# Two small reorderings in a pipelined attention: a copy two maxima further on, a transpose behind a weighing

## The edit

VectorE copies the finished rows of pair P-2 out after maximum 7 of pair P instead of after maximum 5, for P even (2, 4, 6); for P odd it stays at 5. TensorE transposes the next pair's maximum behind the weighing of the same chunk instead of ahead of it, when the running pair is odd (1, 3, 5); for even pairs it stays where it was.

```diff
         MASKS_FIRST, MASKS_LATER = 3, [1, 3, 5, 7]
         AHEAD = 2
+
+        SAVE_AT = [7, 5]
         ORDER = "wkabr"
...
                         next_a(n > 1)
                         pass_b_head(L, p, c)
                         next_a(n > 2)
-                        if c == BCH - 2 and p + 1 < PAIRS:
+                        if c == BCH - 2 and p + 1 < PAIRS and p % 2 == 0:
                             max_rows(L, p + 1)
                         if p + 1 == PAIRS and c >= 3:
                             combine(L, range(4 * (c - 3), min(4 * (c - 2), H - 2)))
                         k = BCH * p + c
                         if k and k % 2 == 0:
                             weigh(L, (k - 2, k - 1))
+                        if c == BCH - 2 and p + 1 < PAIRS and p % 2:
+                            max_rows(L, p + 1)
                         if k == BCH * PAIRS - 1:
                             weigh(L, (k - 1,))
...
                     for a in range(AHEAD if p >= 2 else 0, ACH):
                         maxima(L, p, a)
-                        if a == 5 and p >= 2:
+                        if p >= 2 and a == SAVE_AT[p % 2]:
                             save(L, p - 2)
                     negate(L, p)
```

## The computation

```python
def _L0_xattn_ref(hidden_states, encoder_hidden_states, attention_mask, Wq, bq, Wk, bk, Wv, bv, Wo, bo):
    # N = 64 rows, T = 6272 keys, C = 128, H = 16 heads of D = 8
    q = (hidden_states @ Wq.T + bq).reshape(B, N, H, D).transpose(0, 2, 1, 3)
    k = (encoder_hidden_states @ Wk.T + bk).reshape(B, T, H, D).transpose(0, 2, 1, 3)
    v = (encoder_hidden_states @ Wv.T + bv).reshape(B, T, H, D).transpose(0, 2, 1, 3)
    scores = jnp.einsum('bhnd,bhtd->bhnt', q, k) * scale + attention_mask[:, None, :, :]
    attn = jax.nn.softmax(scores, axis=-1)
    out = jnp.einsum('bhnt,bhtd->bhnd', attn, v)
    out = out.transpose(0, 2, 1, 3).reshape(B, N, C)
    return out @ Wo.T + bo
# layer 1: the same with where(mask, -inf, scores)
x = x + _L0_xattn_ref(_layernorm(x), ctx_1024, mask_BxSxS2_ff0, ...)
x = x + _L0_attn_ref(_layernorm(x), ...)
x = x + _L0_ffn_ref(_layernorm(x), ...)
x = x + _L1_xattn_ref(_layernorm(x), ctx_1024, ctx_1024, mask_SxS2_bk1, ...)
x = x + _L1_attn_ref(_layernorm(x), ...)
x = x + _L1_ffn_ref(_layernorm(x), ...)
```

## Baseline

| | before |
|---|---|
| measured, median of 3 (lowest, highest) | 381.33 us (381.19, 383.32) |
| the profiled execution: time, span | 382.45 us, 380.7 us |
| TensorE matmul busy (PE) | 324.2 us, 85% |
| VectorE busy (DVE) | 246.2 us, 65% |
| ScalarE busy (ACT) | 221.0 us, 58% |
| GpSimd busy (POOL) | 83.2 us, 22% |
| share of PE in the chain that ended last | 60% |
| share of DVE in it | 18% |

### Its profile

One profiled execution on the slowest core, in us unless ns is written; L12 is line 12 of the kernel. 1 busy time (PEld: TensorE's weight loads), 2 busy tenths in 40 slices (PEclk: granted clock), 3 DMA queues, 4 the chain that ended last, 5 costly groups with the idle time before them and its releaser, 6 DMA issues.

```text
span 380.7 us, 9775 instructions
## 1 busy us (share of the span) xinstructions
PE 324.2 (85%) x3913; PEld 231.4 (61%) x3913; DVE 246.2 (65%) x813; ACT 221.0 (58%) x324; POOL 83.2 (22%) x71
## 2 busy tenths in 40 slices
PE   2968977599999999988788799999999897966883
PEld 1436935477778777753367566776776775445662
DVE  5657387277788684544345798887878305896276
ACT  1346627278978889667553377898888970300000
POOL 5059350000000010990100594000001000300300
PEclk9989999699999999999899999999999998899698
DMA  6999599554525303214538823544630000000000
GB/s 240 332 321 269 158 267 314 123 129 100 105 56 129 76 3 87 75 38 145 163 110 208 155 57 74 113 110 91 130 75 2 2 3 2 0 1 2 0 2 3
DMA packets 18973, 40.60 MB, mean 107 GB/s; under 512 B 2608, under 2 KB 13872, under 8 KB 18800
## 3 DMA queue, kind: packets, MB, share of 16 engines
q1 hardware_dynamic: 18928, 39.98, 40.6%
HBM read 30.31 MB, written 9.67 MB: 105 GB/s over the span
## 4 chain that ended last, share of the span: by engine, by line
PE 60%; DVE 18%; DMA 8%; issue 6%; ACT 4%; SPq 2%; POOL 0%; DVEq 0%; ACTq 0%; POOLq 0%
PE outb L751 13%; PE bank L677 10%; PE wide L694 9%; DMA keys<-key_parts 5%; PE wide L596 4%; DMA key_parts<-kparts 3%; DVE junk L1165 3%; PE wide L718 2%; PE wide L719 2%; PE wide L580 2%; PE wide L599 2%; PE wide L721 2%; PE wide L614 2%; ACT probs L1043 2%; SPq L411 2%
## 5 line engine op out<-in xcount | busy, mean ns | idle before, releaser
L1043 ACT ACTIVATE probs<-wide 128x896 f32<-128x896 f32 x112 | 101.7, 908 | 38.4 <-PE wide L694 37.2
L694 PE MATMUL wide<-qstack,keys 99*128 99x128 bf16 x784 | 100.0, 220 | 0.4 <-DVE qstack L1187 0.4
L677 PE MATMUL bank<-keys,qstack 96*128 96x448 bf16 x224 | 80.7, 360 | 12.2 <-DMA keys<-key_parts 5.7
L1165 DVE CUSTOM_DVE_ANT_0 junk<-bank,mask 128x448 bf16<-128x448 f32 x112 | 66.4, 623 | 24.1 <-PE bank L677 22.4
L1030 ACT ACTIVATE wide<-seed 128x512 f32<-128x512 f32 (+1 forms) x112 | 67.2, 601 | 12.5 <-PE wide L736 9.1
L694 PEld LDWEIGHTS wide<-qstack,keys 99*128 99x128 bf16 x784 | 66.7, 98 | 12.5 <-issue 2.1
L1165 DVE CUSTOM_DVE_ANT_0 junk<-bank,mask_hm 128x448 bf16<-128x448 f32 x112 | 64.1, 621 | 11.0 <-PE bank L677 10.7
L751 PE MATMUL outb<-probs,vpair 128*18 128x128 f32 x1568 | 59.6, 274 | 1.3 <-ACT probs L1043 1.2
L751 PEld LDWEIGHTS outb<-probs,vpair 128*18 128x18 f32 x1568 | 43.3, 97 | 7.9 <-issue 1.7
L511 POOL COPY vpair<-values 128x784 f32<-128x784 f32 x16 | 13.5, 841 | 157.0 <-PE outb L751 138.3
L677 PEld LDWEIGHTS bank<-keys,qstack 96*128 96x128 bf16 x224 | 21.7, 97 | 30.6 <-DVE cmax L1165 13.8
(11 more groups left out here) (282 smaller groups left out, 435.3 us busy)
## 6 DMA issues: line engine op xcount, KB each, us to landing
key_parts<-kparts SPq DMA_DIRECT2D x14, 336.0 KB, 2.8
keys<-key_parts SPq DMA_DIRECT2D x14, 336.0 KB, 4.7
keys<-key_parts SPq DMA_DIRECT2D x16, 252.0 KB, 3.8
keys<-key_parts SPq DMA_DIRECT2D x14, 224.0 KB, 5.0
ctxT<-in_ctxT SPq DMA_DIRECT2D x3, 896.0 KB, 7.5
key_parts<-keys SPq DMA_DIRECT2D x8, 336.0 KB, 4.5
keys<-key_parts SPq DMA_DIRECT2D x16, 168.0 KB, 3.9
w<-in_weights SPq DMA_DIRECT2D x1, 2504.0 KB, 17.3
```

Of the source, the lines that this page charges most:

```text
L677: mm(bank[a % 2][:, 0:AW], qstack[0:QK, p, :], keys[kb][0:QK, a * AW:(a + 1) * AW], start=True, stop=True).then_inc(a_scored, 1)
L694: return mm(wide[n % 2][:, 128 * i:128 * i + 128], keys[g % KEY_BUFS][0:QKM, t], qstack[0:QKM, p, :], start=start, stop=stop, skip_group_c ...
L1043: A(probs[n % PROB_BUFS][:, :], wide[n % 2][:, 0:BW], ACT.Exp).then_inc(exped, 1)
L1165: V.tensor_tensor_reduce(out=junk[:, a % 2, :], in0=bank[a % 2][:, 0:AW], in1=m[:, a * AW:(a + 1) * AW], scale=1.0, scalar=-3e38, op0=ALU. ...
```

## Expected

The prediction took TensorE to set the pace in the two cross attentions. Gains of 3.4 and 2.8 us, at most 6.2, less 1.2 for ScalarE, left 5.0: 381.3 - 5.0 = 376.3 us, range 374.6 to 379.4.

## On the chip

Run time went down by 1.2%.

| | before | after |
|---|---|---|
| first measurement, median (lowest, highest) | 381.97 us (381.19, 383.32), 4 executions | 378.60 us (376.31, 381.98), 4 executions |
| ratio after / before, 95% interval | | 0.9876 (0.983 to 0.9921) |
| the profiled execution: time, span | 382.45 us, 380.7 us | 380.80 us, 379.0 us |
| PE busy | 324.2 us | 324.2 us |
| DVE busy | 246.2 us | 247.1 us |

The ratio stands for 4.7 us less (3.0 to 6.5 us): 381.97 x 0.0124. The two medians lie 3.4 us apart.

A forecast was written before the change was run, and what follows sets the result against it.

The forecast's parts named there:

- The copy held up TensorE, and the wait went to the end: Both cross attentions, pairs 2, 4 and 6: copying rows out two maxima later returns 0.57 us at six places, 3.4 us.
- The transpose behind the weighing: Odd pairs: TensorE's 0.48 us wait for VectorE's five small steps goes, some 0.47 us at six places, 2.8 us.
- the weighing covers the wait: Odd pairs: the weighing, about 1 us on TensorE, covers its 0.48 us wait for VectorE's five small steps.
- The deduction of 1.2 us for ScalarE: Second layer: ScalarE needs about 1.5 us a chunk at a rhythm of some 1.65, so 1.2 us may be lost.
- the second part: Odd pairs, next pair's maximum transposed behind the weighing: 0.47 us at each of six places, 2.8 us.
- The way to a slower kernel: Later copies delay VectorE's maxima; score matmuls wait 0.2 us more at a dozen places and more, giving 383.5 us.

## Review

### Why the prediction was right in outcome and wrong in two of its terms

The forecast was 376.3 us, 5.0 us less than before, in a range of 374.6 to 379.4 us. Measured was a median of 378.6 us, and a ratio of 0.9876 (0.983 to 0.9921), which is 4.7 us less. That is a gain of 1.2%, on the side of 1% that I held likelier, though the interval begins at 0.8%. The main cause of the gain is the copy of the finished rows two maxima later, alone worth 3.5 of the 4.4 us that the traces give; the late transpose adds about 1 us. These sums are taken from distances between two copies of finished rows that lie two pairs apart, over which the granted clock was 1.00: 24.70 us before and 23.96 us after in the first attention, 23.43 and 22.72 us in the second, with three such places in each.

- **The copy held up TensorE, and the wait went to the end: right.** VectorE stood in front of the copy until TensorE had weighed, and TensorE then waited for the maximum behind the copy. I priced it at 0.57 us at each of six places, as the weight load's idle time of 0.78 us less the usual 0.21 us. With the copy moved and nothing else changed, two pairs (one such place) took 24.13 us instead of 24.70 us in the first attention and 22.84 us instead of 23.43 us in the second, 3.5 us in all. I had 3.4 us.
- **The transpose behind the weighing: the right wait, the wrong price.** I took the whole stop of TensorE ahead of it, 0.47 us at six places and 2.8 us in all, as won. With only the transpose moved, two pairs took 0.18 us less in the first attention and 0.15 us less in the second, 1.0 us in all. On top of the moved copy it was 0.17 and 0.12 us (24.13 to 23.96 us, 22.84 to 22.72 us). The stop did go, but a new one of 0.31 us came at the third score matmul behind the transpose. VectorE's copy of the transposed maximum, which I expected to wait 0.1 to 0.2 us longer, did not wait for it at all. The step that failed is that the weighing covers the wait and that what VectorE does behind it comes early enough: the maximum of the last piece, the five small steps, two maxima, the fill of the queries and a third maximum run back to back on VectorE, and the third maximum frees the bank of a score matmul. Before, TensorE waited for this chain in its middle; now it waits at its end. What could be won by reordering TensorE was about what VectorE idled inside the chain, 0.17 us before the change.
- **What shows that VectorE's chain was the limit.** With the copy moved, the transpose in its old place and three of the five small steps left out for pairs 2, 4 and 6, two pairs became 0.51 us shorter in both attentions than with the copy moved alone (24.13 to 23.62 us, 22.84 to 22.33 us): the stop of TensorE vanished and nothing took its place. The same omission on top of the whole change brought 0.21 and 0.22 us; there the fill stood still for 0.40 us until the late transpose was through.
- **The deduction of 1.2 us for ScalarE: the wrong place.** I took it off because ScalarE works about 1.5 us a chunk in the second attention. The copy alone brought 0.59 us there and 0.57 us in the first attention, where ScalarE has more slack (20.7 us busy in 24.7 us before the change, against 20.7 in 23.4), so ScalarE took nothing. The 1.8 us that the second part failed to bring and the 1.2 us taken off for a reason that wasn't there partly cancelled: 6.2 - 1.2 = 5.0 us forecast, 4.4 us in the traces. That the sum came so near was luck in this part; the copy's 3.4 us were not.
- **The way to a slower kernel did not come about.** It was that the later copies push VectorE's maxima behind and the score matmuls wait for them. With the copy alone the weight loads of the score matmuls waited less for maxima, not more: 0.8 us in 4 waits instead of 2.4 us in 6, over the same 53 us of the first attention (92 to 145 us). The new wait for a maximum came behind the late transpose, and it gave back part of a gain and never more than it.

The measured 4.7 us and the 4.4 us from the traces agree within the interval. Around the steady part lies code that the change doesn't touch and that differs from one execution to the next by as much as the change brings. In the profiled executions, the stretch from the transpose of the first pair's maximum to that of the second took 17.77 us before (54.78 to 72.55) and 19.55 us after (55.02 to 74.57), and with only the transpose moved 17.74 us. Those 1.8 us, and 0.7 us at the first of the six places (last section), are the main reasons why the profiled execution after is only 1.65 us faster than that before (382.45 and 380.80 us). The 1.8 us are no effect of the change, whose first altered instruction comes later, apart from a possible one through memory layout, which no run tested. They are a wait for the keys (total us, times, longest us), after and then before:

```profile
PE bank L679 <- DMA keys<-key_parts: 7.5, 1, 7.5
```

```profile
PE bank L677 <- DMA keys<-key_parts: 5.7, 1, 5.7
```

The Trainium skill, on the page "Perfetto Trace Analysis", section "Optimization Strategies", advises, where the matmul engine idles for other engines, to optimize those that block the critical path. This case agrees, with numbers: shortening VectorE's chain was worth 0.51 us a place, and moving TensorE's instruction out of the way of it 0.15 to 0.18 us.

### What to carry to other kernels

Before pricing a removed wait at its full length, follow the engine that was waited for to the next thing that the waiting engine needs from it: if it is busy all that way, the wait only moves, and the gain is about the idle time inside its chain. A wait that the waiting engine caused itself, as here the copy that stood in VectorE's queue until TensorE had weighed, was worth its full length once other work could go ahead of it. When single executions scatter by more than the effect, measure the distance between two repeats of one instruction in the steady part of the trace; here it repeated within 0.02 us and separated effects of 0.15 us in 380.

### What the runs showed of the hardware

The time outside the steady part depends on the clock that TensorE was granted, and that differed between executions of the same code. The last 79 to 82 us (from the transpose of the last maximum to the end), which no kernel here changed, took 81.12 us after at a mean granted clock of 0.89, and 79.41 us with the copy alone at 0.96. The other four traces fit in: 79.5 us at 0.95, 81.2 and 81.4 us at 0.90, 82.3 us at 0.88. Windows of the changed kernel and of the one with the copy alone (us of the window; busy us and number of instructions of PE, PEld, DVE, ACT and POOL; granted clock, DMA share, GB/s):

```profile
297.90:379.00 81.10, 62.10 (x557) 44.22 (x554) 44.56 (x149) 16.89 (x28) 6.90 (x4) 0.89 0.01 2
```

```profile
295.00:374.40 79.40, 57.89 (x558) 41.41 (x554) 44.54 (x149) 16.90 (x28) 6.91 (x4) 0.96 0.01 2
```

VectorE's and ScalarE's busy times are the same in both; only TensorE's differ, 62.10 and 57.89 us. A long stop for data cost twice in these traces. In the changed kernel TensorE stood still for 7.5 us until the keys had landed, and the granted clock was 0.71 over those 7.8 us and 0.62 over the 7.4 us of full work behind them. In the kernel before, behind a stop of 5.7 us, it was 0.72 over as long a stretch of full work (70.6 to 78.0 us). The changed kernel:

```profile
64.80:72.60 7.80, 0.31 (x9) 0.03 (x1) 0.90 (x7) 0.66 (x2) 0.00 (x0) 0.71 0.98 183
72.60:80.00 7.40, 7.40 (x76) 5.58 (x77) 3.73 (x12) 3.08 (x5) 0.00 (x0) 0.62 0.30 69
```

The Trainium skill, on the page "TensorE: Matmul & The Clock Gate", part 1 (the HAM clock gate), says that the throttled rate of 1.2 GHz is the default and that activity releases it to 2.4 GHz. This trace agrees: behind the stop TensorE worked without a pause at a granted clock of 0.50 from 72.6 to 78.0 us, the lower level, and at 1.00 from 78.5 us on, and the mean of 0.62 is a mixture of the two. With the wait 1.8 us longer than in the kernel before, the first two steady pairs (from the second transpose to the fourth) took 25.70 us against 25.74 us. Before and after:

```profile
72.55:98.29 25.74, 24.93 (x411) 19.58 (x410) 19.41 (x70) 20.76 (x28) 1.68 (x2) 0.96 0.46 98
```

```profile
74.57:100.27 25.70, 25.55 (x411) 19.92 (x409) 19.54 (x70) 20.77 (x28) 1.68 (x2) 0.93 0.46 97
```

The same 411 matmuls kept TensorE busy 0.62 us longer at the lower mean clock, so there the clock took back most of the 0.74 us that the change wins over two pairs. With the copy alone and a wait of 5.4 us they took 25.14 us. Whether the length of the stop or the moment at which it fell set the clock behind it is not shown.
